# Attention over paged keys and values: keys loaded transposed by page, values gathered by row from GpSimd

### Which function is being tuned?

```python
kc = k_cache[block_table].reshape(bsz, L, HK, D)      # L = 512
vc = v_cache[block_table].reshape(bsz, L, HK, D)
k_all = jnp.concatenate([kc, k], axis=1)              # 640 keys
v_all = jnp.concatenate([vc, v], axis=1)
scores = jnp.einsum('bqhd,bkhd->bhqk', q, k_all) * SCALE
scores = jnp.where(valid[:, None, None, :], scores, -1e+30)
probs = jax.nn.softmax(scores, axis=-1)
o = jnp.einsum('bhqk,bkhd->bqhd', probs, v_all)
return jnp.einsum('bse,de->bsd', o.reshape(bsz, seqlen, HQ * D), Wo)
```

### What was edited?

Keys and values are no longer stored side by side. Keys lie in memory as pages of 128 x 32 (feature by token) and are loaded already transposed into `kraw`, by 16 loads of 128 rows of 128 B; TensorE's four transposes go, and the splits read SBUF instead of PSUM. Values lie as single rows of 512 B. GpSimd fetches them with four indirect gathers of 128 rows for each step, from a table of row numbers that VectorE computes in the first layer; the gathers of the first two steps are issued in the first layer. SyncE loads the keys of step v+1 in pass v (before: keys and values of step v+2), ahead of the mask; the load of `raw` now stands behind that of `rope`. The low part of the weight chunk moves from GpSimd to VectorE, behind its first `pt_lo`.

```diff
@@ load_pages
-            sp.dma_start(kv[PSIZE * (j % PPT):PSIZE * (j % PPT + 1), j // PPT, :],
-                         t["kv"][bass.ds(hk, 1), bass.ds(page, 1)].rearrange("a b t n -> (a b t) n")
-                         ).then_inc(s_kv, 16)
+            sp.dma_start(kraw[:, PSIZE * j:PSIZE * (j + 1)],
+                         t["k_pages"][bass.ds(hk, 1), bass.ds(page, 1)].rearrange("a b d n -> (a b d) n")
+                         ).then_inc(s_k, 16)
+def gather_values(nc, t, rows, vraw, s_v):
+    for c in range(CT):
+        nc.gpsimd.indirect_dma_start(vraw[:, c, :], None, t["v_rows"],
+                                     bass.IndirectOffsetOnAxis(rows[:, c:c + 1], 0)).then_inc(s_v, 16)
@@ first layer, GpSimd
+                if st.fixed and 2 <= st.value < 4:
+                    if st.value == 2:
+                        pool.wait_ge(s_rows_out, 1)
+                    nc.gpsimd.tensor_copy(shared.rows[p][:, :], shared.row_table[:, p * CT:(p + 1) * CT]).then_inc(s_rows_out, 1)
+                    pool.wait_ge(s_rows_out, st.value)
+                    gather_values(nc, t, shared.rows[p], shared.vraw[p], shared.s_v[p])
@@ first layer, VectorE
+            dve.wait_ge(s_pages, 16)
+            chain(nc.vector.tensor_copy(row_f[:, :], page_i[:, :]))
...
+            for hk in range(HK):
+                last = nc.vector.tensor_scalar(shared.row_table[:, hk * B * CT:(hk + 1) * B * CT], row_f[:, :],
+                                               float(hk * PAGES * PSIZE), None, ALU.add)
+            last.then_inc(s_rows_out, 1)
@@ attention, SyncE
+                if st.has(-1, STEPS) and st.has(1, STEPS):
+                    b = st.number(lambda v: (v + 1) & (B - 1))
+                    hk = st.number(lambda v: (v + 1) >> 3 & (HK - 1))
+                    load = load_pages(nc, sp, t, shared, b, hk, kraw[q], s_k[q])
+                    sp.wait_ge(ev["kc_lo"], st.past(-1))
+                    st.hold()
+                    load()
                 if st.has(0, STEPS) and st.has(1, STEPS):
...
-                if st.has(0, STEPS) and st.has(2, STEPS):
-                    b = st.number(lambda v: (v + 2) & (B - 1))
-                    hk = st.number(lambda v: (v + 2) >> 3 & (HK - 1))
-                    load = load_pages(nc, sp, t, shared, b, hk, kv[p], s_kv[p])
-                    sp.wait_ge(ev["kc_put"], st.past())
-                    sp.wait_ge(ev["v_out"], st.past())
-                    st.hold()
-                    load()
@@ attention, TensorE
-                if st.has(1, STEPS):
-                    pe.wait_ge(s_kv[st.parity(1)], st.loads(1, NPP))
-                    pe.wait_ge(ev["pt_lo_out4"], st.past(-1))
-                    for c in range(CT):
-                        last = nc.tensor.transpose(ring[0][:, c * 128:(c + 1) * 128], kv[i1][:, c, 0:D], ident[:, :])
-                    last.then_inc(ev["kc_put"], 1)
@@ attention, ScalarE
-                    act.wait_ge(ev["kc_put"], st.past())
-                    nc.scalar.copy(kt_hi[:, 0:L], ring[0][:, :]).then_inc(ev["kc_hi"], 1)
+                    act.wait_ge(s_k[st.parity()], st.loads(0, NPP))
+                    act.wait_ge(ev["s_put3"], st.past(-1))
+                    nc.scalar.copy(kt_hi[:, 0:L], kraw[i0][:, :]).then_inc(ev["kc_hi"], 1)
@@ attention, GpSimd
-                if st.has(0, CHUNKS - AHEAD):
-                    pool.wait_ge(ev["w_hi_out"], st.past())
-                    at = st.number(lambda v: ((v + AHEAD) >> 3 & 1) * WCOLS + ((v + AHEAD) & (B - 1)) * WC)
-                    nc.gpsimd.tensor_tensor(w_lo[:, bass.ds(at, WC)], raw[i0][:, :],
-                                            w_hi[:, bass.ds(at, WC)].bitcast(F32), ALU.subtract).then_inc(ev["w_lo_out"], 1)
+                if st.has(0, STEPS) and st.has(2, STEPS):
+                    at = st.number(lambda v: (v + 2) * CT)
+                    nc.gpsimd.tensor_copy(rows[i0][:, :], row_table[:, bass.ds(at, CT)]).then_inc(ev["rows_out"], 1)
+                    pool.wait_ge(ev["rows_out"], st.past())
+                    pool.wait_ge(ev["v_out"], st.past())
+                    st.hold()
+                    gather_values(nc, t, rows[i0], vraw[i0], s_v[i0])
@@ attention, VectorE
+                if st.has(0, CHUNKS - AHEAD):
+                    dve.wait_ge(ev["w_hi_out"], st.past())
+                    at = st.number(lambda v: ((v + AHEAD) >> 3 & 1) * WCOLS + ((v + AHEAD) & (B - 1)) * WC)
+                    nc.vector.tensor_tensor(w_lo[:, bass.ds(at, WC)], raw[i0][:, :],
+                                            w_hi[:, bass.ds(at, WC)].bitcast(F32), ALU.subtract).then_inc(ev["w_lo_out"], 1)
```

More of the change, by code:

```diff
@@ L130 @@
 ATTENTION_EVENTS = {
-    "pe": f"proj q_put kc_put kn_put wo_done {names('s_put', G)} {names('pt_put', KT)} {names('pv', KT)}",
+    "pe": f"proj q_put kn_put wo_done {names('s_put', G)} {names('pt_put', KT)} {names('pv', KT)}",
     "act": f"vn_out sq_k sq_out k_rot_out o_hi_out q_hi kc_hi kn_hi w_hi_out {names('exp', G)} {names('pt_hi_out', KT)}",
-    "dve": f"q_parts k_parts o_lo_out q_lo kc_lo kn_lo rs_early rs_late acc {names('mx', G)} {names('nb', G)} "
+    "dve": f"w_lo_out q_parts k_parts o_lo_out q_lo kc_lo kn_lo rs_early rs_late acc {names('mx', G)} {names('nb', G)} "
            f"{names('pt_lo_out', KT)}",
-    "pool": "ms rms_out qk_sum norm v_hi_out v_out w_lo_out",
+    "pool": "rows_out ms rms_out qk_sum norm v_hi_out v_out",
 }
@@ L162, in split3, with load_pages @@
     return done
-def load_pages(nc, sp, t, shared, b, hk, kv, s_kv, first=0, n=NPP):
+def load_pages(nc, sp, t, shared, b, hk, kraw, s_k, first=0, n=NPP):
     _, pages = nc.values_load_multi_w_load_instructions(
@@ L237, in first_layer @@
         seq_f = sb("seq_f", [128, B])
+        page_i = sb("page_i", [128, B * CT], I32)
+        row_f = sb("row_f", [128, B * CT])
+        quarter = sb("quarter", [128, 1])
         tok = sb("tok", [128, 1])
@@ L274, in first_layer @@
         s_lora, s_rows, s_wide, s_consts = sem("s_lora"), sem("s_rows"), sem("s_wide"), sem("s_consts")
-        s_ids, s_factor = sem("s_ids"), sem("s_factor")
-        s_v, s_prior, s_sin, s_router = sem("s_v"), sem("s_prior"), sem("s_sin"), sem("s_router")
+        s_ids, s_factor, s_pages, s_rows_out = sem("s_ids"), sem("s_factor"), sem("s_pages"), sem("s_rows_out")
+        s_chain, s_prior, s_sin, s_router = sem("s_v"), sem("s_prior"), sem("s_sin"), sem("s_router")
         block = ctx.enter_context(nc.Block())
@@ L296, in body @@
                     sp.dma_start(lora_b[:, :], t["lora_b"]).then_inc(s_lora, 16)
+                    sp.dma_start(page_i[:, :], t["page_of_row"]).then_inc(s_pages, 16)
                 elif st.has(1, B) and not (st.fixed and st.value == 0):
@@ L337, in body @@
                     u, quarter = divmod(st.value, B // 2) if st.fixed else (1, p)
-                    load_pages(nc, sp, t, shared, u, 0, shared.kv[u], shared.s_kv[u], NPP // 4 * quarter, NPP // 4)()
+                    load_pages(nc, sp, t, shared, u, 0, shared.kraw[u], shared.s_k[u], NPP // 4 * quarter, NPP // 4)()
                 if st.fixed and st.value == B - 1:
@@ L534, in chain @@
                 count[0] += 1
-                ins.then_inc(s_v, 1)
-                dve.wait_ge(s_v, count[0])
+                ins.then_inc(s_chain, 1)
+                dve.wait_ge(s_chain, count[0])
             dve.wait_ge(s_consts, 3)
@@ L583, in _ @@
             angles()
+            dve.wait_ge(s_pages, 16)
+            chain(nc.vector.tensor_copy(row_f[:, :], page_i[:, :]))
+            chain(nc.vector.tensor_scalar(quarter[:, :], tok[:, :], float(PSIZE), None, ALU.is_ge))
+            for g in range(2, PPT):
+                chain(nc.vector.scalar_tensor_tensor(out=quarter[:, :], in0=tok[:, :], scalar=float(g * PSIZE), in1=quarter[:, :],
+                                                     op0=ALU.is_ge, op1=ALU.add))
+            chain(nc.vector.tensor_scalar(row_f[:, :], row_f[:, :], quarter[:, :], float(PSIZE), ALU.subtract, ALU.mult))
+            chain(nc.vector.tensor_scalar(row_f[:, :], row_f[:, :], tok[:, :], None, ALU.add))
+            for hk in range(HK):
+                last = nc.vector.tensor_scalar(shared.row_table[:, hk * B * CT:(hk + 1) * B * CT], row_f[:, :],
+                                               float(hk * PAGES * PSIZE), None, ALU.add)
+            last.then_inc(s_rows_out, 1)
             for c in range(2, CH):
@@ L652, in attention_and_last @@
     ident, attn, w_hi, w_lo = shared.ident, shared.attn, shared.w_hi, shared.w_lo
-    kv, x1t, rope, mask = shared.kv, shared.x1t, shared.rope, shared.mask
-    s_kv, s_x1t, s_rope, s_mask = shared.s_kv, shared.s_x1t, shared.s_rope, shared.s_mask
+    kraw, vraw, x1t, rope, mask = shared.kraw, shared.vraw, shared.x1t, shared.rope, shared.mask
+    rows, row_table = shared.rows, shared.row_table
+    s_k, s_v, s_x1t, s_rope, s_mask = shared.s_k, shared.s_v, shared.s_x1t, shared.s_rope, shared.s_mask
     ctx = ExitStack()
@@ L731, in body @@
```

(53 more changed lines are left out.)

### What did one profiled run look like?

One profiled execution on the slowest core, in us unless ns is written; L12 is line 12 of the kernel. 1 busy time (PEld: TensorE's weight loads), 2 busy tenths in 40 slices (PEclk: granted clock), 3 DMA queues, 4 the chain that ended last, 5 costly groups with the idle time before them and its releaser, 6 DMA issues.

```text
span 1271.4 us, 32257 instructions
## 1 busy us (share of the span) xinstructions
PE 1225.2 (96%) x7192; PEld 1058.8 (83%) x7192; DVE 863.7 (68%) x2134; ACT 740.4 (58%) x2002; POOL 729.4 (57%) x863
## 2 busy tenths in 40 slices
PE   5987999999999999999999999999999999999987
PEld 3666888888888888888888888888888888888765
DVE  5454766676776667777666777666667766676656
ACT  3323666666666666666666666666666666666522
POOL 3565666555556655555665555666555566555425
PEclk9997999999999999999999999999999999999999
DMA  7875333333333333333332333333333333333102
GB/s 263 281 267 190 121 118 120 124 97 105 119 119 119 123 108 97 117 119 119 121 120 94 111 119 119 119 124 104 99 119 119 119 122 112 96 116 119 35 17 100
DMA packets 97434, 156.57 MB, mean 123 GB/s; under 512 B 21881, under 2 KB 54778, under 8 KB 96386
## 3 DMA queue, kind: packets, MB, share of 16 engines
q1 hardware_dynamic: 97122, 156.12, 37.2%
q10 hardware_dynamic: 288, 0.19, 0.0%
HBM read 145.71 MB, written 10.51 MB: 123 GB/s over the span
## 4 chain that ended last, share of the span: by engine, by line
PE 88%; DVE 2%; issue 1%; ACT 1%; POOL 1%; DVEq 0%; ACTq 0%; POOLq 0%
PE slot L860 18%; PE ring L829 11%; PE slot L159 7%; PE slot L161 7%; PE slot L160 7%; PE o_bank L159 6%; PE o_bank L160 6%; PE o_bank L161 6%; PE wo_bank L159 5%; PE wo_bank L160 5%; PE wo_bank L161 5%; PE ring L903 2%; PE ring L911 2%; PE ring L787 1%; PE slot L942 1%
## 5 line engine op out<-in xcount | busy, mean ns | idle before, releaser
L1138 POOL TENSOR_SCALAR prob<-prob,rsum 128x640 f32<-128x640 f32 x256 | 200.3, 803 | 356.4 <-DVE rsum L1271 356.4
L991 ACT CAST pt_hi<-ring 128x512 fp32r<-128x512 f32 x320 | 187.7, 588 | 205.0 <-PE ring L829 205.0
L1186 DVE TENSOR_TENSOR pt_lo<-ring,pt_hi 128x512 fp32r<-128x512 f32 x320 | 220.3, 688 | 76.2 <-ACT pt_hi L991 70.4
L1048 ACT ACTIVATE prob<-score,nbias,rms 128x640 f32<-128x640 f32 x256 | 236.3, 923 | 25.3 <-DVE nbias L1265 25.1
L1261 DVE CUSTOM_DVE_ANT_0 score<-slot,mask 128x640 f32<-128x640 f32 x256 | 208.6, 815 | 2.9 <-PE slot L860 2.9
L829 PE MATMUL ring<-ident,prob 128*128 128x128 f32 x1280 | 191.1, 272 | 0.0
L829 PEld LDWEIGHTS ring<-ident,prob 128*128 128x128 f32 x1280 | 156.7, 140 | 35.1
L159 PE MATMUL slot<-w_hi,x1ts 128*128 (+1 forms) x512 | 179.6, 351 | 3.1 <-PEq L187 3.1
L161 PE MATMUL slot<-w_hi,x1ts 128*128 (+1 forms) x512 | 174.3, 340 | 0.0
L160 PE MATMUL slot<-w_lo,x1ts 128*128 (+1 forms) x512 | 173.1, 338 | 0.0
L1114 POOL TENSOR_TENSOR qk_rot<-qk_cos,qk_sin 128x640 f32<-128x640 f32 x64 | 99.9, 1562 | 85.3 <-DVE qk_sin L1229 85.3
(11 more groups left out here) (172 smaller groups left out, 2536.6 us busy)
## 6 DMA issues: line engine op xcount, KB each, us to landing
kv<-in_kv SPq DMA_DIRECT2D x1024, 32.0 KB, 1.6
x1ts<-x1t_scratch SPq DMA_DIRECT2D x64, 512.0 KB, 3.2
mask<-mask_scratch SPq DMA_DIRECT2D x64, 320.0 KB, 4.3
raw<-in_weights SPq DMA_DIRECT2D x63, 320.0 KB, 3.9
rope<-rope_scratch SPq DMA_DIRECT2D x64, 256.0 KB, 4.1
wc<-in_adapter_w SPq DMA_DIRECT2D x8, 1024.0 KB, 5.9
x1t_scratch<-x1t SPq DMA_DIRECT2D x8, 512.0 KB, 5.3
raw_a<-in_weights SPq DMA_DIRECT2D x9, 320.0 KB, 6.1
```

The source lines that it names most:

```text
L991: nc.scalar.copy(pt_hi[u][:, :], ring[kt % 2][:, :]).then_inc(ev[f"pt_hi_out{kt}"], 1)
L1048: nc.scalar.activation(prob[i0][:, h, :], score[h % 2][:, :], ACT.Exp, bias=nbias[:, h:h + 1], scale=rms[i0][:, h:h + 1], accum_out=psum_r ...
L1138: last = nc.gpsimd.tensor_scalar(prob[i0][:, h, :], prob[i0][:, h, :], rsum[:, h:h + 1], 1.0, ALU.mult, ALU.mult)
L1186: nc.vector.tensor_tensor(pt_lo[u][:, :], ring[kt % 2][:, :], pt_hi[u][:, :].bitcast(F32), ALU.subtract).then_inc(ev[f"pt_lo_out{kt}"], 1)
```

### What were the times without the change?

| | |
|---|---|
| median of 3 runs | 1274.34 us (1273.03 to 1276.78) |
| profiled execution, its own time | 1273.27 us |
| its span in the profile | 1271.4 us, 32257 instructions |
| PE busy | 1225.2 us (96%) |
| PEld busy | 1058.8 us (83%) |
| DVE busy | 863.7 us (68%) |
| ACT busy | 740.4 us (58%) |
| POOL busy | 729.4 us (57%) |
| DMA | 97434 packets, 156.57 MB, mean 123 GB/s |
| page loads (`kv<-in_kv`) | 1024, 32 KB each, 1.6 us to landing |

### Faster or slower?

Run time went up by 1.2%.

The kernel after takes 1289.47 us (median of 4 runs, 1287.83 to 1291.82), the kernel before 1274.1 us beside it: ratio 1.0119, 95% interval 1.0097 to 1.0141. The forecast was faster; it is 1.2% slower. The span of the profiled execution grew by 14.4 us, from 1271.4 to 1285.8.

A forecast was written before the change was run, and what follows sets the result against it. TensorE's saving of 29 us would give about 1245 us, but SyncE's queue of page loads was expected to bind first, letting the last key copy come only 7.5 us earlier: 1274 - 7.5 is 1267 us, between 1250 and 1296.

The forecast's parts named there:

- TensorE's four transposes of cached keys: Attention steps, TensorE: without the transposes the second product starts earlier, some 0.45 us a step, 29 us in all.
- SyncE's queue binds first: Attention steps: SyncE's page loads take 17.24 us a step, a little slower than TensorE's 17.04, and wait for nothing.
- The last group of page loads: SyncE, loads for step 63: ends at about 1180 us, so the last key copy comes at most about 7.5 us earlier.
- The row table of the first layer: First layer: the added row table was put at 0 to 2 us.
- 62 groups of page loads: SyncE's queue after the first layer: still 62 groups, with as many issues as before, sixteen taking 8.69 us.
- The rival: SyncE's issues: 128 small rows cost 0.03 us more than 32, 0.5 us a step, about 1297 us; slower given 0.36.
- four gathers: GpSimd in each step: loses 1.57 us of w_lo, idled 5.51 us, so they fit at under about 1.7 us each.
- gap for `w_lo`: VectorE in the attention steps: room for w_lo while it waits for the output projection; no size given.

### Why was the prediction wrong?

**The main cause.** The kernel after is slower because SyncE's queue, which reads 16 page numbers and issues 16 page loads in each step, had become the bound, and the change made it start later and run slower. Its step takes 17.42 us (17.24 before), where TensorE's, without the transposes, takes 16.74 us. With one load of 16 neighbouring pages in the place of the 16 loads, the same bytes, and the gathers left in, the kernel took 1259.9 us, against 1289.5 with the 16; with the 16 loads kept, the gathers of the attention steps left out and `w_lo` back on GpSimd it still took 1290.2 us. The same single load in the kernel before changed nothing (1272.5 against 1273.6 us).

**TensorE's four transposes of cached keys would give 0.45 us a step, 29 us.** The price of a step was right, the sum was too high. With the 16 loads replaced by one, an undisturbed step is 16.74 us against 17.17 before, 0.43 less. From the first key copy to the last that gave 22 us, since the third key copy of the kernel before came 2.3 us sooner behind the second (14.8 against 17.1 us) and two later steps were 0.7 us longer. The 17.04 us of the prediction was an average over those short first steps too; against the undisturbed 17.17 the queue's 17.24 was slower by only 0.07 us.

**SyncE's queue binds first, so that little of it is kept.** Right, and the central point. In the kernel after ScalarE waits for the key loads in 49 steps, 106.7 us in all, and 61% of the chain is SyncE's. Until its lead over the key copies was used up, at about step 13, the kernel did run at 16.74 us a step.

**The last group of page loads ends at about 1180 us, as before.** This is the step that failed. I carried over the old start and the old rate, only because the number of groups was the same, and so came to 7.5 us less than before, 1267 us. The last group starts at 1194.21 us against 1170.29, 23.9 us later. SyncE's first load of the attention and its group for step 3, in the kernel before:

```profile
102.64 0.34 SPq L723 DMA_DIRECT2D x1ts<-x1t_scratch  x1
...
134.88 8.70 SPq L173 DMA_DIRECT2D kv<-in_kv  x16
```

and in the kernel after:

```profile
109.56 0.34 SPq L755 DMA_DIRECT2D x1ts<-x1t_scratch  x1
...
150.09 9.54 SPq L173 DMA_DIRECT2D kraw<-in_k_pages  x16
```

So the delay has three parts:

| part | before | after | later by |
|---|---|---|---|
| SyncE's first load of the attention | 102.64 | 109.56 | 6.9 us |
| from there to the group for step 3 | 32.2 | 40.5 | 8.3 us |
| from there to the last group, 60 steps | 1035.4 | 1044.1 | 8.7 us |

The last group ends 23.0 us later. Of that, 8.6 us are absorbed by the slack that the kernel before had (its last key copy came 9.9 us behind the last group, the new one 1.3 us), and 14.4 us are left: the last key copy moved from 1189.7 to 1204.1, and the span from 1271.4 to 1285.8.

**The row table of the first layer costs 0 to 2 us.** I priced VectorE's arithmetic and forgot the gathers that the change puts there. Each of the two sets held GpSimd for 5 us or more ahead of the sum `x1b`, for which SyncE waited: 1.8 us in all in the kernel before, 8.9 us in the kernel after. SyncE's waits for it, before and after, then the timeline of GpSimd in the kernel after:

```profile
SPq L97 <- POOL x1b L517: 1.8, 5, 0.4
```

```profile
SPq L97 <- POOL x1b L536: 8.9, 4, 5.8
```

```profile
43.34 0.18 POOL L522 COPY rows<-row_table 128x4 uint32<-128x4 uint32 x1
43.83 1.23 POOL L184 DMA_INDIRECT vraw<-in_v_rows,rows  x1 [0.30 <-POOL rows L522]
...
47.87 0.94 POOL L184 DMA_INDIRECT vraw<-in_v_rows,rows  x1 [0.30 <-issue]
48.84 1.27 POOL L536 TENSOR_TENSOR x1b<-attn,biases 128x512 f32<-128x512 f32 x1
```

With the gathers behind the sum, SyncE entered the attention 4.8 us earlier, and the kernel took 1285.2 us, 4.3 less, of which about 1.3 are a difference between the two series of runs. The end of the first layer also scatters between profiles: with the gathers ahead of the sum it came at 109.6 us in the kernel after, and at 106.4, 109.9 and 112.3 us in three kernels with the same first layer; with the gathers behind the sum at 104.8 and 106.5 us. So its part is known to some 3 us.

**There are still 62 groups of page loads after the first layer.** The count is right, but the prediction did not ask where they stand. The key loads of step v+1 now stand in pass v, behind its `rope` and `raw`, and in the first passes the queue waits there for TensorE and VectorE. With the gathers behind the sum and the first group also put ahead of the other loads of its pass, that group came 6.8 us earlier and the second 0.3 us (8.5 and 2.0 us, counted from SyncE's first load of the attention). The kernel took 1283.2 us against 1285.2, a difference within the noise. So that one order accounts for about 2 of the 8.3 us. The rest goes with the chain of waits in the first passes; which link weighs most was not taken apart.

**The rival: 128 small rows cost SyncE 0.03 us more per issue than 32 rows, 30 us in all.** This was the right rival with too high a price. An issue took 333 ns against 316, both for the 32 rows of 1 KB of the kernel before and for 32 rows of 512 B. With 32 rows of 512 B a step of the queue took 17.22 us and the kernel 1274.8 us, 15 us less, of which 12 are the rate. For one issue 17 ns for 96 more rows is little; on a queue that is the bound it adds up. That this rival's 1297 us lies near the measured 1289.5 is partly luck: its 30 us of rate were 12, and the later start, 15 us in all, was not in it. It also lay just outside the stated range, which ended at 1296.

**GpSimd has room for four gathers at under 1.7 us.** Right: 0.98 us each, 1.44 us with the idle time ahead of them (116.0 us over 256 gathers).

**VectorE has a gap for `w_lo`.** Right in effect, since the step with SyncE relieved is TensorE's, but the operation took 1.83 us, and the gap, VectorE's wait for the output projection in the kernel before, was 1.0 us a step (58.6 us in 61 steps).

### What carries over to other kernels?

An engine that issues loads shows no busy time and may show no wait: compare the period of its queue with the period of the step. A queue at 17.24 us under a step of 17.17 us costs nothing as long as it has a lead, but it caps every gain elsewhere, and then most of a late start and each 10 ns of an issue reach the end. Before work is taken from the first engine, take issues and register reads from the second: the same change with one load for each step, of neighbouring pages and not those of the table, was 1.2% faster than before, and with 16 it was 1.2% slower.

The Trainium skill ("DMA: Bandwidth & Descriptors", section "Rules for kernel authors") says that spreading loads over several issuing engines gives no bandwidth and only saves sequencer issue time. Issue time is what was short here, 8.84 us of 17.42 for the page loads alone, and 5.8 us more for the reading of their numbers. A kernel with a part of them on another engine was not run.

### What did the runs show of the hardware?

A subtraction on VectorE with both inputs in SBUF is stretched by GpSimd's work. From the timeline of after:

```profile
601.66 1.57 POOL L1140 TENSOR_TENSOR qk_rot<-qk_cos,qk_sin 128x640 f32<-128x640 f32 x1 [1.82 <-DVE qk_sin L1256]
...
601.96 1.96 DVE L1264 TENSOR_TENSOR w_lo<-raw,w_hi 128x640 f32 x1
```

`w_lo` began 0.3 us behind `qk_rot` and ended at 603.92, which is 0.69 us after `qk_rot` ended at 603.23. That looks like a wait inside and then a run of about 0.7 us. The split of the cached keys changed in the same way when its input moved from PSUM to SBUF, from 0.68 to 1.17 us in the mean. It is the meeting with GpSimd's work and not SBUF itself that costs. With the gathers left out and `w_lo` back on GpSimd, GpSimd's operations fall elsewhere in the step, and the same split from SBUF is at 0.69 us in the median:

```profile
L1230 DVE TENSOR_TENSOR kt_lo<-kraw,kt_hi x61: 691/693/1360, 151.0 to 1196.0; 128x512 fp32r<-128x512 f32 x61
```

By the Trainium skill ("SBUF — State Buffer", section "SBUF: two separate sides") the two engines share one pair of ports under an exclusive lock, taken by a VectorE operation with two SBUF inputs against a GpSimd operation that reads SBUF, and the loser blocks until the other is done. These rows agree.

An indirect gather of 128 rows of 512 B holds GpSimd for 0.98 us, with 0.3 us ahead of most of them and 0.86 us ahead of the first of each four, behind the copy of the row numbers. Two of the 256 gathers came only after 2.1 us (at 609.47 and 1097.43 us). That is put down to issue, and its cause stays open. In the kernel with one key load for each step two gathers came late in the same way (at 601.19 and 1070.69 us), each just ahead of one of the two steps that took 0.7 us more than the others (from the key copies at 604.7 and 1074.2 us on).
